# Attention ahead of the next unit's first key on TensorE, its sum in two tiles, and three smaller moves

## The diff under test

On TensorE, attention's matmuls of unit i+2 are issued ahead of key chunk 0 of unit i+1 and no longer after it, and the transposes of the gated rows `rk` of unit i-1 go ahead of the first value chunk. On ScalarE, the exponential of the gate moves ahead of relu and square of chunk 0. On VectorE, the search of places (`max_index`) moves ahead of attention's sum, and that sum's tile `t1` gets two buffers, so its wait on GpSimd's residual is for the unit before the last.

```diff
-        t1 = sb("t1_tok", [P, GROUPS, P])
+        t1 = sb("t1_tok", [P, 2, GROUPS, P])
...
@@ scalar, step(i) @@
+                if real(c):
+
+                    wait(act, neg_ready, c)
+                    nc.scalar.activation(ex[:, :], lg[:, :], ACT.Exp, bias=neg[:, c[0] % 2:c[0] % 2 + 1],
+                                         accum_out=csum[:, bass.ds(num(c), 1)]).then_inc(exp_ready, 1)
                 if real(e):
                     relu(e, 0)
                     square(e, 0)
-                if real(c):
-
-                    wait(act, neg_ready, c)
-                    nc.scalar.activation(ex[:, :], lg[:, :], ACT.Exp, bias=neg[:, c[0] % 2:c[0] % 2 + 1],
-                                         accum_out=csum[:, bass.ds(num(c), 1)]).then_inc(exp_ready, 1)
...
@@ vector, step(i) @@
+                if real(c):
+                    nc.vector.max_index(mi[:, c[0] % 2, :], mx[:, c[0] % 2, :], lg[:, :]).then_inc(index_ready, 1)
                 if real(f):
 
-                    wait(dve, res_ready, at(f, -1))
+                    wait(dve, res_ready, at(f, -2))
                     for n, h in enumerate((1, 0)):
                         wait(dve, att_done, f, 2, n + 1)
-                        tt(flat(half(t1[:, :, :], h)), flat(half(t0[:, f[0] % 2, :, :], h)),
+                        tt(flat(half(t1[:, f[0] % 2, :, :], h)), flat(half(t0[:, f[0] % 2, :, :], h)),
                            ms[:, h * HALF:(h + 1) * HALF], ALU.add).then_inc(t1_ready, 1)
-                    stats(2, t1, lambda k: wait(dve, t1_ready, f, 2, k), (1, 0))
-                if real(c):
-                    nc.vector.max_index(mi[:, c[0] % 2, :], mx[:, c[0] % 2, :], lg[:, :]).then_inc(index_ready, 1)
+                    stats(2, t1[:, f[0] % 2, :, :], lambda k: wait(dve, t1_ready, f, 2, k), (1, 0))
...
@@ tensor, step(i) @@
                 if real(i):
                     key(i, 1)
-                if real(i):
-                    value(i, 0)
                 if real(b):
                     wait(pe, rk_ready, b)
 
                     turn_all(lambda g: rk[:, g * P:(g + 1) * P], rk_turned,
                              (t1_ready, at(f, -1)), (recep_ready, at(i, -1)), (lg_ready, at(c, -1)), halves=(1, 0))
+                if real(i):
+                    value(i, 0)
...
                     project(ms, i, HID, False, (0,)).then_inc(recep_done, 1)
-                if real(e):
-                    wait(pe, y2_ready, e, 2)
-                    key(e, 0)
                 if real(f):
                     wait(pe, silu_ready, f)
 
                     for h in (1, 0):
                         wait_first(h, (recep_ready, i), (y1_ready, f))
                         for g in range(h * GROUPS // 2, (h + 1) * GROUPS // 2):
                             last = mm(ms[:, g * P:(g + 1) * P], sl[:, g * P:(g + 1) * P], col("w_out"),
                                       start=True, stop=True)
                         last.then_inc(att_done, 1)
+                if real(e):
+                    wait(pe, y2_ready, e, 2)
+                    key(e, 0)
```

More of the change, by code:

```diff
@@ L169, in metaformer_kernel @@
         share = res[:, :, :, :].rearrange("p a g c -> p a (g c)")
-        part = t1[:, :, :].rearrange("p g c -> p (g c)")
+        part = t1[:, 0, :, :].rearrange("p g c -> p (g c)")
         up_sb = z1[:, :, :].rearrange("p (a g) c -> p a (g c)", a=2)
-        down_sb = [z1, t1]
+        down_sb = [z1[:, :, :], t1[:, 0, :, :]]
         final = res[:, :, :, :].rearrange("p a g c -> p (a g) c")
@@ L393, in step @@
                     wait(pool, x1_ready, at(e, -2), 2)
-                    nc.gpsimd.tensor_tensor(out=res[:, e[0] % 2, :, :], in0=t1[:, :, :], in1=xt[:, e[0] % 4, :, :],
+                    nc.gpsimd.tensor_tensor(out=res[:, e[0] % 2, :, :], in0=t1[:, e[0] % 2, :, :], in1=xt[:, e[0] % 4, :, :],
                                             op=ALU.add).then_inc(res_ready, 1)
@@ L532, in step @@
                                              scale=0.5).then_inc(recep_ready, 1)
-                if real(e):
-                    relu(e, 0)
-                    square(e, 0)
                 if real(c):
@@ L540, in step @@
                                          accum_out=csum[:, bass.ds(num(c), 1)]).then_inc(exp_ready, 1)
+                if real(e):
+                    relu(e, 0)
+                    square(e, 0)
                 if real(a):
@@ L641, in step @@
                     wait(dve, z2_turned, at(e, -1))
-                    scale_rows(2, z2, t1[:, :, :], e)
+                    scale_rows(2, z2, t1[:, e[0] % 2, :, :], e)
                 if real(b):
@@ L841, in _ @@
                 dve.wait_ge(down_done, half * (n + 1))
-                nc.vector.tensor_copy(flat(down_sb[n][:, :, :]),
+                nc.vector.tensor_copy(flat(down_sb[n]),
                                       src[:, :]).then_inc(down_copied, 1)
```

## The computation

```python
x = x + conv(_ln_c(x), ...)            # (4, 128, 128, 128) f32
# conv: the block on x, plus the block on x with h and w swapped. The block, per token t of 128 channels:
t = _ln(t, ln0_g, ln0_b)
y1 = _ln(t, ln1_g, ln1_b)
t = t + einsum('btc,oc->bto', sigmoid(y1) * y1, W_out)            # "attention"
wht = einsum('btc,oc->bto', _ln(t, ln2_g, ln2_b), W_whiten)
k = square(relu(einsum('btc,hc->bth', wht, W_key)))               # 512 hidden
r = sigmoid(einsum('btc,oc->bto', wht, W_recep))
t = t + r * einsum('bth,ch->btc', k, W_value)
# after the blocks: a mixture of 64 experts on the tokens
logits = einsum('bsd,ed->bse', _ln_t(t), gate_w) + gate_b
vals, idx = top_k(softmax(logits, axis=1).transpose(0, 2, 1), 8)  # 8 tokens of each expert
# the picked tokens are pooled, pass through two expert layers (gelu between), and are added back
```

## Where the time went without the edit

| | |
|---|---|
| median of 3 runs | 1470.79 us (1468.45 to 1473.43) |
| the profiled execution: time, span | 1469.61 us, 1467.8 us |
| busy: TensorE, VectorE, ScalarE, GpSimd | 92%, 86%, 78%, 80% |
| TensorE clock granted, mean | 0.976 of full speed |
| start of attention's matmuls in two steps that follow each other | 649.04 us, 668.94 us |

### Its profile

How to read it: one execution, slowest core, us unless ns; L and a number is a source line. 1 busy time by engine, 2 the same in 40 slices (tenths; PEclk the granted TensorE clock), 3 DMA queues, 4 the chain that set the end, 5 groups by cost and what they waited for, 6 DMA issues and landing times.

```text
span 1467.8 us, 23218 instructions
## 1 busy us (share of the span) xinstructions
PE 1354.2 (92%) x6552; PEld 885.6 (60%) x6552; DVE 1262.3 (86%) x2688; ACT 1144.8 (78%) x1651; POOL 1178.7 (80%) x1012
## 2 busy tenths in 40 slices
PE   3889999999999999999999999999999999991692
PEld 2656666666666666666666666666666666650362
DVE  4699999999999999999999999999999999876551
ACT  3679888889888888888888988888988888861220
POOL 6788889988888998888998888998888899633204
PEclk9999999999999999999999999999999999995797
DMA  2163323233333233332323332323333223227670
GB/s 86 34 239 116 115 94 106 89 113 114 114 100 100 92 108 114 114 110 90 101 100 115 114 114 96 100 89 114 114 114 100 100 93 118 77 91 256 258 329 29
DMA packets 70332, 171.49 MB, mean 117 GB/s; under 512 B 8208, under 2 KB 40976, under 8 KB 66064
## 3 DMA queue, kind: packets, MB, share of 16 engines
q1 hardware_dynamic: 69264, 168.85, 33.5%
q0 software_dynamic: 1024, 2.10, 0.5%
HBM read 102.76 MB, written 68.16 MB: 116 GB/s over the span
## 4 chain that ended last, share of the span: by engine, by line
PE 75%; DVE 16%; POOL 3%; issue 3%; DMA 1%; ACT 1%; SPq 0%; DVEq 0%; POOLq 0%
PE kv L908 24%; PE key L893 18%; PE misc L883 11%; PE misc L967 8%; PE misc L893 6%; PE misc L948 5%; DVE work L709 4%; DVE work L623 3%; DVE stats L617 3%; DVE t_tok L699 2%; DVE unit_index L703 1%; DVE x_tok L648 1%; PE key L1031 1%; PE misc L1031 1%; PE kv L1007 1%
## 5 line engine op out<-in xcount | busy, mean ns | idle before, releaser
L908 PE MATMUL kv<-hidden,constants 128*128 128x512 f32 x1024 | 498.0, 599 | 2.1 <-ACT hidden L475 2.1
L359 POOL TENSOR_TENSOR rstd<-var,minus_half 128x8 f32<-128x8 f32 x256 | 425.5, 1662 | 15.0
L470 ACT ACTIVATE hidden<-key,bias_key_recep 128x1024 f32<-128x1024 f32 x256 | 282.9, 1105 | 66.9 <-PE key L893 65.0
L908 PEld LDWEIGHTS kv<-hidden,constants 128*128 128x128 f32 x1024 | 180.3, 189 | 166.3 <-issue 113.5
L475 ACT ACTIVATE hidden<-hidden 128x1024 f32<-128x1024 f32 x256 | 271.2, 1059 | 8.1
L380 POOL TENSOR_TENSOR work<-work,g_b_twice 128x1024 f32<-128x1024 f32 x64 | 202.3, 3162 | 33.4 <-DVE work L709 33.3
L893 PE MATMUL key<-y_chan_hi,w_key_recep_hi 128*128 128x512 f32 x512 | 218.5, 427 | 0.0
L479 ACT ACTIVATE z_tok<-t_tok,shift,rstd 128x128 f32<-128x128 f32 x512 | 208.9, 479 | 7.5 <-POOL shift L362 7.5
L893 PE MATMUL key<-y_chan_lo,w_key_recep_hi 128*128 128x512 f32 x512 | 201.5, 394 | 0.0
L893 PE MATMUL key<-y_chan_hi,w_key_recep_lo 128*128 128x512 f32 x512 | 200.3, 391 | 0.0
L355 POOL TENSOR_TENSOR var<-stats,eps_of_sums 128x8 f32<-128x8 f32 x256 | 110.0, 430 | 111.0 <-DVE stats L617 106.6
(11 more groups left out here) (168 smaller groups left out, 2131.7 us busy)
## 6 DMA issues: line engine op xcount, KB each, us to landing
x_tok<-x_dram SPq DMA_DIRECT2D x64, 512.0 KB, 4.0
out_dram<-x_tok SPq DMA_DIRECT2D x64, 512.0 KB, 2.7
z_parked_rows<-z_blocks SPq DMA_DIRECT2D x256, 128.0 KB, 3.5
work<-z_parked_rows SPq DMA_DIRECT2D x64, 512.0 KB, 3.2
expert_weights<-wff_dram SPq DMA_DIRECT2D x16, 1024.0 KB, 9.4
work<-wff_dram SPq DMA_DIRECT2D x8, 1024.0 KB, 13.0
hidden<-wff_dram SPq DMA_DIRECT2D x4, 1024.0 KB, 8.7
x_tok<-wff_dram SPq DMA_DIRECT2D x4, 1024.0 KB, 11.2
```

The lines of the kernel that those rows point to most:

```text
L359: tt(out=rs, in0=var, in1=g_half[:, :], op=ALU.pow).then_inc(s, 1)
L470: nc.scalar.activation(hid[:, ch, :], kps[ch % 2][:, :], ACT.Relu, bias=bias_kr[:, ch:ch + 1]).then_inc(relu_done, 1)
L908: last = mm(kv[:, h * HALF:(h + 1) * HALF], col("w_value")[:, ch * P:(ch + 1) * P], hid[:, ch, h * HALF:(h + 1) * HALF], start=(ch == 0), ...
```

## Measured

New time over old: 1.0417, so slower.

The kernel after takes 1531.53 us (median, 1530.48 to 1532.67), the one before 1469.65 us in the same runs. The ratio is 1.0417, with a 95% interval of 1.0395 to 1.0438: slower by about 62 us. The prediction was 1527 us, with a range of 1485 to 1548. The clock doesn't make the difference: in the step from 649.32 to 669.13 us before, and in the one from 658.72 to 679.65 us after, the granted TensorE clock is 1.00.

A forecast was written before the change was run, and what follows sets the result against it. Bound: a ring through ScalarE and TensorE, 14.75 plus about 5.15 us. Attention adds 1.95 us, 1.01 comes off: about 0.95 more a step, some 20.85 us, 59 us over about 62 steps; 1527 us, range 1485 to 1548.

The forecast's parts named there:

- Attention's way into the ring: TensorE: attention starts 3.75 us after y1's readout, ends at 5.45; next relu comes at 7.1, 1.95 us later than before.
- The rest of the ring: ScalarE, relu 0 to y1's readout: 14.75 us loses the exponential's 0.71 and a wait of 0.30, 1.01 together.
- The term of the exponential: ScalarE, relu 0 to y1's readout: moving the exponential takes back 0.71 us a step.
- The forecast 59 us: Whole kernel: about 0.95 us more a step, over about 62 full steps.
- What held the step before: ScalarE and TensorE: relu 0 to y1's readout, 14.75 us, then about 5.15 to the next relu, make the step.
- That VectorE's gain is worth nothing: VectorE: its 1.16 us wait for attention and its wait on GpSimd go, giving only slack outside the ring.
- The prediction's own rival: TensorE's small stalls behind VectorE's late sums, about 0.5 us a step, hold it; they vanish, about 1440 us; chance faster 0.13.
- Turning the gated rows ahead of the first value: TensorE: gives ScalarE time to finish chunk 0, moving work without removing any; no size given.

## Afterwards

### Why the prediction was right, and what in it was wrong

**The main cause.** A ring is a round of work in which each piece waits for the one before and the last piece releases the first one of the next step; the longest ring sets the step. With attention ahead of the next unit's key chunk 0, the step is a ring through ScalarE and TensorE: the relu of chunk 0, ScalarE's fixed list up to the readout of y1, then on TensorE the gate, the last value half and the receptance, the readout of the receptance's first half, attention, key chunk 0, and the relu again. It is 20.93 us long where a step took 19.92. The whole change took 1531.53 us. With key chunk 0 alone put back ahead of attention it took 1437.26 us; with attention alone put ahead in the kernel before, 1574.32 us in one run. The exchange of these two pieces of TensorE's list costs 94 us, and the other parts, VectorE's above all, give 33 back.

**Attention's way into the ring: right, a little too small.** It was forecast that attention starts 3.75 us after y1's readout and that the next relu comes at 7.1 us. The kernel after shows 3.75 and 7.30. Attention took 1.80 us up to the first key instead of 1.70, and from that key's start to the relu it was 1.75 instead of 1.66 us.

**The rest of the ring: right in size, one term without a reason.** The prediction took 1.01 us off ScalarE's 14.75 us (the exponential 0.71, the wait ahead of chunk 3's relu 0.30), hence 13.74; it measured 13.63. It didn't say why the wait should close. With attention alone moved, in the kernel before, chunk 3's relu no longer waited, so attention's leaving the stretch between key chunks 0 and 1 is what closed it. In sum 20.85 us was forecast, and the mean step is 20.93. The difference of 1.01 us a step over about 61 steps is the 62 us. The term of the exponential was checked alone: back behind the relu of chunk 0 in the kernel after, it brought the time to 1572.75 us in one run, 0.72 us a step. The forecast 59 us, added to the median of 1470.79 us, make 1530 us and not quite the 1527 that was stated.

**What held the step before: wrong.** The prediction said that the same ring, of 14.75 and 5.15 us, was the bound before, with attention outside, and that VectorE wasn't in it. The 5.15 us was what the step left over; the rows give 5.06 (664.07 to 669.13). And the 14.75 contained a wait of 0.30 us for key chunk 3, a first sign that something else was longer. Moving the exponential alone changed nothing (1468.99 us, ratio 0.9992, 0.9981 to 1.0004). What set the 19.9 us was a ring through VectorE and GpSimd. Attention's sum may not overwrite its one tile before GpSimd has read it for the residual. From that sum VectorE works 5.33 us without a gap, GpSimd takes over 0.16 us later and ends the residual after 14.30 us, and the next sum starts 0.12 us behind it: 19.91 us. TensorE and ScalarE followed at this pace, TensorE with stalls of 0.40 us a step behind VectorE's late closing sum. With VectorE's part of the change alone, the step fell to 19.48 us, and there the relu's ring does fit, with 14.42 and 5.05 us. So the prediction had a ring that comes second, 0.4 us shorter than it thought. That the total came out right is no support for this step of it: the new time is the sum of the new ring's terms, 13.74 and 7.1 us, and they don't need the old ring to bind.

**That VectorE's gain is worth nothing: wrong for the kernel before, right for the whole change.** The prediction put VectorE's wait of 1.16 us down to attention, as the profile's brackets do. In the rows the sum starts 0.12 us after GpSimd's residual in the step shown, and at most that in all 56 steps counted, while the matmuls that it needs had ended 0.88 us before on average; the wait was GpSimd's. With the search of places ahead of the sum and two tiles for it, alone, the kernel took 1440.58 us (ratio 0.9793, 0.9764 to 0.9823). Which of the two does it was not tested apart. In the whole change this gain is under the longer ring and invisible, and VectorE's idle time moved to a 2.26 us wait for ScalarE. The prediction's own rival, small stalls of TensorE behind VectorE's late sums and about 1440 us, was right about the kernel before and about what their end is worth; it failed for the whole change because the exchange makes the other ring longer. So the change held an improvement of 2% and a loss that buried it.

**Turning the gated rows ahead of the first value: right.** It was said to give ScalarE time to finish chunk 0 without removing work. Undone in the kernel after, the first value waited 0.99 us for the square and the kernel took 1544.73 us in one run, 13 us more.

**Busy shares and modelled ends.** The Trainium skill, "Perfetto Trace Analysis", section "Identifying the Most-Contended Engine", says to take the engine with the highest occupancy first, and warns that TensorE's matmul busy share doesn't tell how near it is to its peak, as pipelined instructions look smaller. This case differs: before, TensorE was the busiest with 92%, and the step was held by VectorE and GpSimd, with 86% and 80%; after, TensorE is still the busiest, with 91%, while 24% of the chain is ScalarE's, the least busy of the four at 74%. The same page, in "Tensor Engine Instruction (MATMUL, LD_WEIGHTS)", says that a matmul's end in the profile is computed from the instruction's size and a delay and not observed. The rows fit that: attention's row gives 2.05 us, but key chunk 0 starts 1.80 us after it. For this reason the sums here go by TensorE's starts.

### What to carry to other kernels

When two independent pieces of work on an engine can stand in either order, look first at what each feeds. Here key chunk 0 feeds ScalarE's list of 13.63 us without a gap, and attention feeds a sum on VectorE that had time to spare once the search stood ahead of it: with the key first, VectorE's closing sum was ready 0.8 us before TensorE's turn needed it. The order with the key first took 1437.26 us, the other 1531.53.

Before calling a ring the bound, look for waits inside it: the 0.30 us ahead of chunk 3's relu said that another path was longer. Where an instruction waits for several things, compare its start with the end of each, in many steps: the one at a constant distance, here GpSimd's residual at 0.12 us, is the releaser, whatever the brackets name. And test the parts of a combined change one by one, as this one hid a gain of 30 us under a loss of 94.

### What was not expected of the hardware and the schedule

Two engines with shares of 86% and 80% held the step while TensorE stood at 92% and had 75% of the page's chain, GpSimd 3%. An edit on VectorE's list and one buffer, which removed no work, took 30 us off (1470.47 to 1440.58).

The kernel with VectorE's part alone and the one with the whole change except for the exchange have the same step, 19.48 and 19.49 us. The second contains the first, so the exponential's place and the turned rows added nothing that shows (1440.58 against 1437.26 us, with runs that overlap). In the first the relu's ring fits the step. In the second the exponential is out of that ring, and chunk 3's relu waits 0.30 us for its key again, so another path is as long. Which one stays open; in both kernels the gate on TensorE starts 0.14 us behind y1's readout in nearly every step, so it isn't shown to be TensorE's list alone.

The place of one 0.71 us activation was worth nothing in one kernel (1468.99 us against 1470.47) and 41 us in another (1572.75 against 1531.53). What a move is worth depended wholly on whether it was in the ring that held the step.
